# All mask additions of the first attention on GpSimd, with one counter

### What is the reference?

```python
def _L0_gnn_ref(inlayer, inlayer2, adj_mat, W, b, w1, b1, w2, b2):
    h = inlayer2 @ W.T + b
    f1 = h @ w1 + b1
    f2 = h @ w2 + b2
    logits = f1[:, None] + f2[None, :]
    bias_mat = NEG_BIG * (1.0 - (adj_mat > 0).astype(jnp.float32))
    coefs = jax.nn.softmax(jax.nn.leaky_relu(logits, LEAKY_SLOPE) + bias_mat, axis=-1)
    return coefs @ inlayer
...
x = x + _L0_gnn_ref(_layernorm(x), inlayer2, adj, W, b, w1, b1, w2, b2)
```

### What does the change do?

VectorE adds no mask any more. GpSimd adds all 256 and counts them on one semaphore; ScalarE's exponential, and VectorE's conversion that reuses a mask buffer, wait for that count alone. The logits, the conversions, the buffers and the rest of the plan stay.

```diff
-DVE_MASKS = 16
...
-                plan += [(j - LEAD, "logit", c, j), (j - LEAD + 3.0, "mask", c, j), (j, "exp", c, j), (j + LAG, "values", c, j)]
+                plan += [(j - LEAD, "logit", c, j), (j, "exp", c, j), (j + LAG, "values", c, j)]
...
                 for u in range(U):
                     c, j = divmod(u, NT)
-                    if not on_dve(u):
-                        pool.wait_ge(logits, u + 1)
-                        pool.wait_ge(converted, c * QN + j // PJ + 1)
-                        pool.tensor_tensor(L[:, u % LS], L[:, u % LS], NM[:, c % 2, j], ALU.add).then_inc(masked_pool, 1)
+                    pool.wait_ge(logits, u + 1)
+                    pool.wait_ge(converted, c * QN + j // PJ + 1)
+                    pool.tensor_tensor(L[:, u % LS], L[:, u % LS], NM[:, c % 2, j], ALU.add).then_inc(masked, 1)
...
-                        last = (c - 2) * NT + (q + 1) * PJ
-                        dve.wait_ge(masked_pool, last - dve_masks(last))
+                        dve.wait_ge(masked, (c - 2) * NT + (q + 1) * PJ)
...
-                def mask(c, j):
-
-                    u = c * NT + j
-                    if on_dve(u):
-                        dve.wait_ge(logits, u + 1)
-                        dve.tensor_tensor(L[:, u % LS], L[:, u % LS], NM[:, c % 2, j], ALU.add).then_inc(masked_dve, 1)
...
-                        if on_dve(u):
-                            act.wait_ge(masked_dve, dve_masks(u) + 1)
-                        else:
-                            act.wait_ge(masked_pool, u + 1 - dve_masks(u))
+                        act.wait_ge(masked, u + 1)
```

More of the change, by code:

```diff
@@ L330, in stage_gat @@
         rows_in, alone_in, steps, rsteps = k.sem("gat_rows_in"), k.sem("gat_alone_in"), k.sem("gat_steps"), k.sem("gat_rsteps")
-        logits, masked_pool, masked_dve = k.sem("gat_logits_done"), k.sem("gat_masked_pool"), k.sem("gat_masked_dve")
+        logits, masked = k.sem("gat_logits_done"), k.sem("gat_masked")
         probs, used, out_done, out_moved = k.sem("gat_probs_done"), k.sem("gat_probs_used"), k.sem("gat_out"), k.sem("gat_out_moved")
[L334 to L340, removed]
         def chunk_plan(c):
@@ L438, in _ @@
                         logit(c, i)
-                    elif what == "mask":
-                        mask(c, i)
                     elif what == "convert":
```

### What did one profiled run look like?

The page is one execution under the profiler, slowest core; times in us unless marked ns, Lnnn a source line. Parts: engine busy times, 40 slices in busy tenths (PEclk is TensorE's granted clock), DMA queues, the critical chain, the costliest instruction groups (busy, mean ns, idle before and its releaser), DMA issues. The chain is left out here.

```text
span 1886.0 us, 36644 instructions; the slowest of 8 cores (1875.4 to 1886.0 us)
## 1 busy us (share of the span) xinstructions
PE 1635.6 (87%) x13628; PEld 1030.9 (55%) x13628; DVE 1478.0 (78%) x2772; ACT 1057.5 (56%) x1903; POOL 1044.4 (55%) x877
## 2 busy tenths in 40 slices
PE   3688889887997898899999999999997789999982
PEld 3588888887544443444444444444444356666661
DVE  4599999997677876888787888788624688888865
ACT  0154444454585565676766767677785545444441
POOL 0288888885441175555555555555553356666660
PEclk9999988999898999999999999999998889999995
DMA  6656666621131013232323232323000400000000
GB/s 197 207 168 180 179 179 179 176 61 28 63 105 36 12 54 105 80 101 79 91 79 101 71 102 76 102 79 101 24 1 29 110 1 1 1 1 1 1 1 10
DMA packets 49958, 149.66 MB, mean 79 GB/s; under 512 B 10197, under 2 KB 14357, under 8 KB 49654
## 3 DMA queue, kind: packets, MB, share of 16 engines
q1 hardware_dynamic: 49206, 145.75, 26.1%
q0 software_dynamic: 576, 1.57, 0.3%
HBM read 141.86 MB, written 0.26 MB: 75 GB/s over the span
## 5 line engine op out<-in xcount | busy, mean ns | idle before, releaser
L1095 POOL TENSOR_TENSOR ga_probs_lo<-ga_probs,ga_probs_hi 128x512 f16<-128x512 f32 x363 | 439.5, 1225 | 393.7 <-ACT ga_probs_hi L1256 392.6
L1253 ACT ACTIVATE ga_probs<-ga_pt 128x512 f32<-128x512 f32 x512 | 306.7, 599 | 227.5 <-PE ga_pt L1349 224.7
L370 POOL TENSOR_TENSOR gat_logits<-gat_logits,gat_nm 128x512 f32<-128x512 f32 x240 | 313.0, 1338 | 102.7 <-DVE gat_logits L409 102.7
L1114 DVE CUSTOM_DVE_ANT_0 ga_junk<-ga_pm,ga_nm 128x1024 bf16<-128x1024 f32 x256 | 311.5, 1217 | 39.2 <-PE ga_pm L1301 34.0
L512 PE MATMUL gat_po<-gat_V,gat_probs 128*128 128x129 f32 x2048 | 287.3, 293 | 36.7 <-ACT gat_probs L469 36.7
L1256 ACT ACTIVATE ga_probs_hi<-ga_pt 128x512 f16<-128x512 f32 x512 | 306.3, 598 | 0.9 <-PE ga_poB L1375 0.9
L1651 POOL TENSOR_TENSOR sa_probs_lo<-sa_probs 128x1024 f16<-128x1024 f32 (+2 forms) x192 | 216.8, 1142 | 126.0 <-ACT sa_probs L1777 125.5
L512 PEld LDWEIGHTS gat_po<-gat_V,gat_probs 128*128 128x128 f32 x2048 | 257.5, 202 | 48.6 <-ACT gat_probs L469 44.8
L469 ACT ACTIVATE gat_probs<-gat_logits,gat_f2s 128x512 f32<-128x512 f32 x256 | 181.0, 721 | 182.0 <-POOL gat_logits L370 131.0
L1777 ACT ACTIVATE sa_probs<-sa_pt 128x1024 f32<-128x1024 f32 (+15 forms) x256 | 159.6, 624 | 178.5 <-PE sa_pt L1722 177.0
L1349 PEld LDWEIGHTS ga_pt<-identb,ga_nm 128*128 128x128 bf16 x2048 | 158.4, 97 | 123.1 <-issue 1.1
(11 more groups left out here) (347 smaller groups left out, 2936.5 us busy)
## 6 DMA issues: line engine op xcount, KB each, us to landing
gat_adj<-in_adjT SPq DMA_DIRECT2D x128, 512.0 KB, 3.7
ga_adj<-in_adj SPq DMA_DIRECT2D x128, 512.0 KB, 3.8
in2T<-in_inlayer2T SPq DMA_DIRECT2D x1, 2048.0 KB, 11.0
sa_KS<-sa_khi SPq DMA_DIRECT2D x16, 128.0 KB
sa_QS<-sa_qhi POOLq DMA_DIRECT2D x8, 128.0 KB, 3.9
sa_KS<-sa_klo SPq DMA_DIRECT2D x8, 128.0 KB
sa_causA<-in_causal_rows SPq DMA_DIRECT2D x1, 512.0 KB
sa_QS<-sa_qlo POOLq DMA_DIRECT2D x4, 128.0 KB, 4.2
```

What stands on the lines that cost most here:

```text
L370: pool.tensor_tensor(L[:, u % LS], L[:, u % LS], NM[:, c % 2, j], ALU.add).then_inc(masked_pool, 1)
L1095: pool.tensor_tensor(Pl[:, n % HSL], Pr[:, n % PSL], Ph[:, n % HSL], ALU.subtract).then_inc(lows_pool, 1)
L1114: dve.tensor_tensor_reduce(junk[:], pm[:, i % 2], NM[c % 2][:, q // 4, keys], 1.0, -2 * BIG, ALU.add, ALU.max, mx[:, c % 2, h, q // 4, q % ...
L1253: nc.scalar.activation(Pr[:, n % PSL], pt[:, n % 2], ACT.Exp).then_inc(probs, 1)
```

### How long did it take before?

| what | value |
|---|---|
| median of 3 runs (lowest, highest) | 1892.85 us (1892.28, 1896.3) |
| the profiled execution, its time and its span | 1888.14 us, 1886.0 us |
| busy over the span: TensorE, VectorE, ScalarE, GpSimd | 1635.6, 1478.0, 1057.5, 1044.4 us |
| logits of this attention on VectorE (L409) | x256, mean 738 ns, 81.7 to 440.6 us |
| mask additions on GpSimd (L370) | x240, mean 1338 ns, 102.7 us idle before them |
| mask additions on VectorE (L417) | x16, shortest 815, median 1340, longest 5643 ns |
| shortest and median mask addition on GpSimd | 1146, 1162 ns |
| conversions of the adjacency (L566) | x128, mean 1154 ns |
| exponentials (L469) | x256, mean 721 ns, 182.0 us idle before them |

### Faster or slower?

New time over old: 0.9947, so faster.

The kernel after takes 1884.54 us (median of 10 runs), the kernel before 1893.80 us (10 runs); the ratio is 0.9947, with a 95% interval of 0.9921 to 0.9973. All ratios in this text leave out the runs in a slower state of the chip (the kernel before had one of 1928.26 us), so they are not exactly those of the medians. The forecast was 1885.4 us.

A forecast was written before the change was run, and what follows sets the result against it. The prediction took gapless VectorE to bound the first attention: about 9 us gained where conversions run, 1 to 2 us lost at the end, net 7.5 us. It forecast 1885.4 us, range 1876 to 1894.

The forecast's parts named there:

- VectorE is the engine to relieve: Mid first attention: VectorE has no gaps, busy 49.55 of 50 us; the change takes 11.7 us of its masks per 200 us.
- GpSimd has room for the additions: First attention, 200 us stretch: GpSimd waits 33.4 us for VectorE's logits, so it can take the masks.
- the conversions would give back half of it: 200 us of first attention: denser GpSimd lengthens 68 adjacency conversions from 1267 to about 1350 ns, returning 5.6 of 11.7 us.
- The sum: First attention: 0.7 us for each of about 13 masks, 9 us, less 1 to 2 us at the end; net 7.5 us.
- The loss of 1 to 2 us at the end: End of the stage, no conversions, GpSimd nearly full: two or three added masks at about 1.16 us, partly in gaps.
- The rival: GpSimd without gaps stretches all 68 conversions to 1.44 us, returning 11.7 us; 1896 us; no own chance, slower overall 0.11.
- TensorE, 89% busy, caps a larger gain: Middle of the first attention: TensorE, busy 44.61 of 50 us, limits any larger gain; no size given.

### Why was the prediction right, and where a step of it was not?

**The main cause.** VectorE makes the logits of all 256 tiles, which GpSimd, ScalarE and TensorE need in turn, and everything it does between them delays them; the mask additions stood there. With VectorE's 16 masks left out altogether the first attention, from its first logit to its last exponential, was 15.9 us shorter (351.2 against 367.1 us) and the kernel took 1873.05 us, against 1889.32 us for the kernel before beside it; adding those 16 on GpSimd costs 7.5 us of that, and the net is the 8.4 us that the change gained (358.7 us). Put the other way, 16 additions that nobody waits for, put back on VectorE in the kernel after, made the attention 12.6 us longer (371.3 us), and 16 instructions of 0.74 us that do not collide with GpSimd made it 6.9 us longer, 3.9 us without a longer wait for TensorE at the turns of the chunks.

**That VectorE is the engine to relieve** was right. It was read from 49.55 busy us of 50 on VectorE against 41.02 on GpSimd. The weak point of such a reading is that busy time holds time held up, so that VectorE could have had room inside its conversions; the extra instructions showed that it has some (6.9 us came through of 11.8), but not enough.

**That GpSimd has room for the additions** was right in the main: its gaps between the first and the last mask went from 49.7 to 14.5 us, and it now adds 25 masks in a row. But they are not free: 0.47 us each, or 0.62 us with VectorE's wait for TensorE's row at the turn of a chunk taken out.

**That the conversions would give back half of it** was the step that failed. The prediction let VectorE's conversions of the adjacency lengthen from 1267 to about 1350 ns in the mean because GpSimd would be denser, 5.6 us in 200 us. They did not: 1236 ns in the same 200 us, and 1228 to 1208 ns between the first and the 211th logit on core 0. The lengthening is there, as the conversions of 1.35 us or more went from 51 to 67 of 105; but those of 0.67 us went from 20 to 30, for which the prediction had no term, and the mean fell. About as much as forecast was given back, by other things. Of the 17.3 us of masks in that stretch 9.7 came through, and the largest returns stand at the turn of the chunk: small additions of 128x4 elements, held up behind GpSimd (1.9 to 6.4 us in six turns), and waits for TensorE's counts and rows (2.0 to 6.0 us). These two make 8.5 us; the rest, the other groups and the overlap between neighbours, comes to 0.9 us the other way. Why the waits grew is open. TensorE is busier in mid-stage (46.25 of 50 us on core 2, 44.61 before), but a faster pace does not explain them alone: with 16 more logit-like instructions on VectorE the attention took 365.6 us, nearly the 367.1 us of before, and these waits were 9.5 us in the mean of the cores. The Trainium skill, "SBUF — State Buffer", section "Who interferes with whom", says that a VectorE instruction with two inputs from SBUF, the on-chip memory, contends with a GpSimd instruction that reads SBUF. The trace agrees: this addition of 128x4, which has two such inputs, took 0.16 us where GpSimd stood still and 1.07 us beside it.

**The sum** came out by luck, because two sizes were alike: what the turns of the chunks gave back is near to what the conversions were to give back. 9 us were forecast for the stretch with conversions and the traces show 9.6 us (311.4 to 301.8 us in the mean of eight cores).

**The loss of 1 to 2 us at the end**, where no conversions run and GpSimd is full, was right in size: from the 211th logit on, 55.7 to 56.9 us. That it comes from the three additions is shown only in part. With VectorE masking those three tiles again this end took 56.3 us; the other half is open, perhaps because GpSimd now comes to the end with more tiles still to do.

**The rival**, that conversions held up by a GpSimd without gaps eat the whole gain (1896 us), did not come about. It was GpSimd's additions that became longer, from 1346 to 1375 ns in the mean of the eight cores.

**That TensorE, 89% busy, caps a larger gain** shows where the gain was larger. In the kernel without VectorE's masks the attention took 345.5 to 354.4 us by core, and VectorE's wait for TensorE's row at the turns, 0.0 to 8.2 us, is nearly the whole difference between the cores.

### What carries over to other kernels?

Where one engine makes the work for the next in a fixed order, price an instruction in that order by an experiment that adds it without anyone waiting for it: here an addition on VectorE, 1.3 to 1.4 us long in the mean, cost 0.7 to 1.2 us, and the same addition cost 0.5 to 0.6 us on the engine that had gaps, by whether the wait for TensorE's row counts and by which run is taken. Moving work between two engines that hold each other up was worth the difference of the two prices here, not the duration that went away. And look for the return at the turns of a loop: here the small instructions and the waits for a third engine there took back 8.5 us on core 0.

### What did the runs show that I had not expected?

A VectorE addition with two SBUF inputs can be held up far longer than one GpSimd instruction. At the end of the attention, where GpSimd adds without a gap, one such mask of the kernel before took 5.64 us on core 2, and one of the extra additions 8.0 us on core 0, where 0.67 us is the shortest. The timeline of the kernel before, core 2, shows GpSimd in one run of 13 additions, 1.12 us each, and VectorE's mask under it:

```profile
416.98 14.60 POOL L370 TENSOR_TENSOR gat_logits<-gat_logits,gat_nm 128x512 f32<-128x512 f32 x13
...
426.48 5.64 DVE L417 TENSOR_TENSOR gat_logits<-gat_logits,gat_nm 128x512 f32<-128x512 f32 x1
```

The Trainium skill, "SBUF — State Buffer", section "SBUF: two separate sides", gives the pair of ports that VectorE and GpSimd share to whichever instruction starts first, for the whole instruction. By that a wait would be that of one addition, an estimate of 1.1 us from the row above (14.60 us for 13). The measurement differs, and it decides: VectorE's mask waited through four or more, and ended 0.54 us after GpSimd's run did, which had come to a tile whose logit VectorE still had to make. The conversions, of one SBUF input, were never longer than 1.45 us in any of these traces.

The second surprise is that GpSimd's price is far under its duration: an addition of 1.38 us cost 0.5 to 0.6 us. Part of the 22 us of the 16 additions went into gaps: GpSimd stood idle for 26.6 us without them and VectorE's masks, and for 14.5 us with them. And a small thing: an instruction of 128x4 elements can take 1.07 us, longer than a logit of 128x512 (0.74 us), when it has to wait its turn.
